# Two token loads issued from ScalarE's program instead of SyncE's, in a two-layer decoder kernel

## The chip, the cores and the metric

The kernel runs on all eight cores of one Trainium2 chip. Each core takes one of eight sequences, 256 tokens of 512 features, with its own copy of all weights; the cores do not talk to each other. The metric is device time in microseconds of the slowest core. A core has TensorE (PE), VectorE (DVE), ScalarE (ACT), GpSimd (POOL), SyncE (SP), which only issues DMAs here, and 16 DMA engines that move data between memory and the core's SBUF.

## What is computed

The reference, cut to its last lines and the two operations that open it:

```python
def _layernorm(x, axis=-1, eps=1e-05):
    m = jnp.mean(x, axis=axis, keepdims=True)
    v = jnp.var(x, axis=axis, keepdims=True)
    return (x - m) / jnp.sqrt(v + eps)

x = x + _L0_attn_ref(_layernorm(x), w_qkv, b_qkv, w_out, b_out)      # causal, 16 heads of 32
x = x + _L0_xattn_ref(_layernorm(x), ctx_2048, ctx_2048)             # attention over features
x = x + _L0_ffn_ref(_layernorm(x), w_gating, w_linear)               # gated MLP, fp8, hidden 2048
x = x + _L1_attn_ref(_layernorm(x), Wq, bq, Wk, bk, Wv, bv, Wo, bo)  # 16 heads of 32
x = x + _L1_xattn_ref(_layernorm(x), ctx_2048, ctx_2048)             # 8 head groups
x = x + _L1_ffn_ref(_layernorm(x), gate_w, w1, w2, w3, sw1, sw2, sw3)  # 8 experts, top 2, and a shared one
```

## The kernel before

Each engine has one program of its own, and semaphores tie the programs together. The six stages (attn0, feature, mlp, attn1, head, experts) follow each other, since each starts with a layernorm over the sum that the one before it left. Within a stage, the order of the steps on PE, ACT and DVE is written out by hand in the table `PLANS` (lines 104 to 196), and each step waits for the semaphores of what it reads. The 256 tokens are two tiles of 128 rows, `m.x[:, 0]` and `m.x[:, 1]`, 256 KB each.

All loads are issued by SP in `load_sync` (lines 470 to 511). Its queue opens with the two token tiles (line 487, `sb_x`), then the first half of the query weights (load 0, part 0), the small `bias_qkv`, the first half of the key weights (load 1, part 0), their second halves, both halves of the value weights, and so on (lines 488 to 500). An attention load is two DMAs of 512 KB, an MLP or expert load two of 768 KB, each into one half of a slot of `sb_stage`. There are four slots. From load 4 on, SP waits before each DMA until the slot's old contents have been converted (lines 479 to 482); up to load 3 it waits for nothing.

Weights come in as float32 and are split into a bf16 upper part, written by ACT (`convert_scalar`, line 441), and a bf16 rest, written by DVE (line 452) or POOL (line 466). In the plans these are the items L plus load plus part: L000 is load 0, part 0.

The opening of attn0, around which everything in this case turns:

- POOL makes the identity matrices (lines 516 to 522). PE waits for them, then issues the plan's "H H k0 T0 T1": 24 matmuls on the identity that only keep it busy (`keep_warm`, line 641), 12 more once the statistics of tile 0 have begun (`warm_in_chain`), and the transposes of the two normalized tiles (line 658).
- DVE waits for tile 0 of the tokens (`norm_statistics`, line 585) and makes its statistics (lines 588, 590, 592), then the same for tile 1. POOL takes the reciprocal root (line 606). DVE normalizes tile 0, then tile 1 (line 599).
- ACT copies the transposed tiles out of PSUM (line 946), and then its plan goes on with the conversions L000 and L010 (line 441), the first query projection out of its bank (P00, line 951), L011 and P01. DVE subtracts (lines 1006, 452, 1010). PE's first projection P00 (line 805) waits for both parts of load 0, part 0.

ACT's first own instruction is a load of its function table (shown at line 946); ahead of the change ACT issues no DMA.

Of the kernel before, what the change touches and what calls it, by code (L numbers as in the profile page):

```python
# [20 lines left out]
NT = S // P  # L21
# [177 lines left out]
def order(phase, engine):  # L199
    return PLANS[phase][engine]  # L200
# [211 lines left out]
def converted(s, n, part):  # L412
    return s.lo[n % SLOTS][part], n // SLOTS + 1


def wait_converted(eng, s, n):
    for part in range(2):
        eng.wait_ge(*converted(s, n, part))
# [15 lines left out]
def convert_scalar(act, nc, m, s, item):  # L434

    n, part = load_half(item)
    whole, there = half_of(m, n, part)
    wait_landed(act, s, n, part)
    if n in s.hi:
        wait_destination(act, s, n)  # L440
        nc.scalar.copy(there[0], whole).then_inc(s.hi[n], 1)  # L441
    else:
        nc.scalar.activation(there[0], whole, ACT.Copy, saturate=False).then_inc(s.lo[n % SLOTS][part], 1)  # L443
# [23 lines left out]
    ins.then_inc(s.lo[n % SLOTS][part], 1)  # L467


def load_sync(sp, m, s, dram, out):  # L470

    xr = dram["x"].rearrange("(i p) d -> i p d", p=P)

    def load(n, parts=range(2)):
        name, at, w = LOADS[n]
        source = dram[name][at[0], at[1]] if name == "attn_w" else dram[name][at]
        for part in parts:

            if n >= SLOTS and w == LOADS[n - SLOTS][2]:
                sp.wait_ge(*converted(s, n - SLOTS, part))  # L480
            elif n >= SLOTS and part == 0:
                wait_converted(sp, s, n - SLOTS)
            half = slice(part * w // 2, (part + 1) * w // 2)
            sp.dma_start(m.stage[:, n % SLOTS, half], source[part]).then_inc(s.w_in[n % SLOTS][part], 16)

    for i in range(NT):
        sp.dma_start(m.x[:, i, :], xr[i]).then_inc(s.x_in[i], 16)
    load(0, [0])
    sp.dma_start(m.bias_qkv[:, :, :], dram["attn_bqkv"]).then_inc(s.bias_qkv_in, 16)
    load(1, [0])  # L490
    for n in range(2):
        load(n, [1])
    load(2)
    sp.dma_start(m.bias_o[:, :, :], dram["attn_bo"].partition_broadcast(P)).then_inc(s.bias_o_in, 16)
    sp.dma_start(m.context[:, :, :], dram["ctx"].rearrange("(i p) d -> p i d", p=P)).then_inc(s.context_in, 16)
    load(3)
    sp.dma_start(m.ct[:, :, :], dram["ctx_t"]).then_inc(s.context_t_in, 16)
    sp.dma_start(m.gate_w[:, :, :], dram["gate_w"]).then_inc(s.gate_w_in, 16)
    for n in range(4, MOE0 + 2):
        load(n)  # L500

    sp.wait_ge(s.sel_ready, 1)
    for part in (1, 2):
        sp.dma_start(m.selreg[part * E:(part + 1) * E, :], m.selreg[0:E, :]).then_inc(s.sel_copied, 16)
    for n in range(MOE0 + 2, len(LOADS)):
        load(n)
    outr = out.rearrange("(i p) d -> i p d", p=P)
    for i in range(NT):
        sp.wait_ge(s.x_done, NT * 5 + i + 1)
        sp.dma_start(outr[i], m.x[:, i, :]).then_inc(s.out_done, 16)  # L510
    sp.wait_ge(s.out_done, 16 * NT)
# [118 lines left out]
def take_tokens(act, nc, m, s, norm, i):  # L630

    bank, _ = summed_in_bank(m, s, norm, i)
    act.wait_ge(s.bn_done, BN_STEPS * (NT * norm + i) + 1)
    nc.scalar.copy(m.x[:, i, :], bank[:, :]).then_inc(s.x_done, 1)
# [29 lines left out]
def numbers(item):  # L664
    return [int(x) for x in item[1:]]
# [270 lines left out]
def attention_scalar(act, nc, m, s, layer):  # L936
    a = Attention(m, s, layer)
    base = a.units

    def fill(item):  # L940
        f, at = Fill(layer, item), numbers(item)
        bank = a.X[f.bank]
        act.wait_ge(s.f_full, f.full)
        if item[0] == "T":
            rows_i = slice(at[0] * P, (at[0] + 1) * P)
            nc.scalar.copy(m.yt_hi[:, :, rows_i], bank[:, :].rearrange("p (c n) -> p c n", c=KC))\
              .then_inc(s.part_hi, 1)
        elif item[0] == "P":
            w, g = at
            act.wait_ge(s.bias_qkv_in, 16)  # L950
            nc.scalar.activation(a.parts[w][0][:, g, :], bank[:, 0:S], ACT.Identity,  # L951
                                 bias=m.bias_qkv[:, layer, w * KC + g:w * KC + g + 1]).then_inc(s.part_hi, 1)

    def take_values(k):
        f = Fill(layer, f"V{k}")
        act.wait_ge(s.f_full, f.full)
        nc.scalar.copy(a.vals[:, k, :], a.X[f.bank][:, :]).then_inc(s.f_free[f.bank], 1)

    def rows(g):
        act.wait_ge(s.mrow_full, base + g + 1)  # L960
        nc.scalar.copy(m.negrow[:, g % 2, :], a.mrow).then_inc(s.negrow_ready, 1)

    def exponentials(g, r):
        if g >= 2:

            act.wait_ge(s.pv_done, base + g - 1)
        act.wait_ge(s.b_full, (base + g) * G + r + 1)
        nc.scalar.activation(a.prob[:, g % 2, r, 0:a.width], a.Y[r][:, 0:a.width], ACT.Exp, scale=a.scale)\  # L968
          .then_inc(s.exp_done, 1)

    def take_sums(g):
        act.wait_ge(s.pv_done, base + g + 1)
        if g >= 2:

            act.wait_ge(s.heads_ready, base + g - 1)
        nc.scalar.copy(a.taken[:, g % 2, :], a.sums[:, :]).then_inc(s.sums_taken, 1)

    def upper_heads(g):
        act.wait_ge(s.heads_ready, base + g + 1)
        nc.scalar.activation(m.heads_hi[:, g, :], a.heads[:, g % 2, :], ACT.Identity,  # L980
                             bias=m.bias_qkv[:, layer, 2 * KC + g:2 * KC + g + 1]).then_inc(s.heads_upper, 1)

    steps = {"R": rows, "E": exponentials, "C": upper_heads, "V": take_values, "D": take_sums,
             "A": lambda i: take_tokens(act, nc, m, s, a.norm + 1, i)}
    for item in order(a.name, "ACT"):
        if item[0] in "TP":
            fill(item)
        elif item[0] == "L":
            convert_scalar(act, nc, m, s, item)
        elif item[0] == "c":  # L990
            context_scalar(act, nc, m, s, *numbers(item))
        else:
            steps[item[0]](*numbers(item))
# [828 lines left out]
def comb_pool(nc, m, s):  # L1822

    nc.gpsimd.memset(Experts(m).comb_t, 0.0).then_inc(s.comb_ready, 1)
# [4 lines left out]
def program(nc, dram, out):  # L1829
    with ExitStack() as ctx:  # L1830
        m, s = Memory(nc, ctx), Signals(nc, ctx)
        with nc.Block() as block:
            @block.sync
            def _(sp):
                load_sync(sp, m, s, dram, out)

            @block.tensor
            def _(pe):
                pe.wait_ge(s.constants, IDENTITY)
                attention_tensor(pe, nc, m, s, 0)  # L1840
                feature_tensor(pe, nc, m, s)
                mlp_tensor(pe, nc, m, s)
                attention_tensor(pe, nc, m, s, 1)
                head_tensor(pe, nc, m, s)
                expert_tensor(pe, nc, m, s)

            @block.scalar
            def _(act):
                attention_scalar(act, nc, m, s, 0)
                feature_scalar(act, nc, m, s)  # L1850
                mlp_scalar(act, nc, m, s)
                attention_scalar(act, nc, m, s, 1)
                head_scalar(act, nc, m, s)
                expert_scalar(act, nc, m, s)

            @block.gpsimd
            def _(pool):
                steps = {
                    "I": identity_pool, "M": masks_pool, "K": ones_pool, "S": selection_pool,
                    "N": norm_pool, "y": hold_pool, "B": bias_pool, "C": context_pool,  # L1860
                }
                for item in order("program", "Pool"):
                    if item[0] == "L":
                        convert_pool(pool, nc, m, s, item)
                    elif item == "G":
                        comb_pool(nc, m, s)
                    else:
                        steps[item[0]](pool, nc, m, s, *numbers(item))

            @block.vector  # L1870
            def _(v):
                attention_vector(v, nc, m, s, 0)
                feature_vector(v, nc, m, s)
                mlp_vector(v, nc, m, s)
                attention_vector(v, nc, m, s, 1)
                head_vector(v, nc, m, s)
                expert_vector(v, nc, m, s)
# [76 lines left out]
```

## Time and profile before

| | us |
|---|---|
| time, median of 3 runs | 340.37 (338.53 to 341.65) |
| time of the profiled execution | 338.13 |
| its span, slowest core (core 2) | 336.4 |
| spans of the eight cores | 330.9 to 336.4 |
| PE busy in core 2's span | 303.0 (90%) |
| DVE, ACT, POOL busy | 211.8, 183.0, 77.6 |

The span goes from a core's first instruction to its last; the time of an execution is a little longer than its slowest core's span, here by 1.7 us. Times in the trace count from the start of the span. "Idle before" is how long an engine stood still ahead of an instruction, and the name behind the arrow is what it waited for. SPq is SP's queue of DMA issues; a DMA's landing is when its semaphore reaches the count that is waited for.

### The profile page before, as it was taken

What the parts mean: (1) busy time and instruction counts of PE and PEld (TensorE: products, weight loads), DVE (VectorE), ACT (ScalarE), POOL (GpSimd) and SP (SyncE); (2) the same over time, 40 slices, a digit from 0 to 9 for tenths busy, and PEclk for the clock granted to TensorE, in tenths of its full rate; (3) what the DMA queues carried; (4) which work ended last, traced back from release to release, by engine and by line L of the source; (5) the groups of instructions that cost most, each with busy time, mean ns of one, the idle gap of its engine ahead of it and who ended that gap; (6) DMA issues with size and microseconds to landing.
All of it is one profiled execution on the core that took longest, in us unless ns stands there. A gap on an engine that the chain in (4) does not pass through costs nothing.

```text
span 336.4 us, 7759 instructions; the slowest of 8 cores (330.9 to 336.4 us)
## 1 busy us (share of the span) xinstructions
PE 303.0 (90%) x3232; PEld 205.9 (61%) x3232; DVE 211.8 (63%) x399; ACT 183.0 (54%) x284; POOL 77.6 (23%) x125
## 2 busy tenths in 40 slices
PE   7996887899995995976999999889999999999996
PEld 6874453545882584544465455578585867867782
DVE  3545266783299445257868777685976776853463
ACT  2548875455997633447453775623565545535520
POOL 5277800101300784291010000000000000048400
PEclk9999999999996999899999999999999999999999
DMA  5999998106680006909000000007285564700001
GB/s 161 338 312 280 295 314 280 61 34 199 240 249 0 2 2 245 305 21 357 18 0 2 2 2 2 4 0 289 88 283 188 188 229 150 283 0 0 3 2 62
DMA packets 10131, 46.15 MB, mean 137 GB/s; under 512 B 1376, under 2 KB 1392, under 8 KB 10096
## 3 DMA queue, kind: packets, MB, share of 16 engines
q1 hardware_dynamic: 10096, 45.65, 40.8%
q8 instruction: 26, 0.43, 0.5%
q14 instruction: 9, 0.07, 0.1%
HBM read 45.12 MB, written 0.52 MB: 136 GB/s over the span
## 4 chain that ended last, share of the span: by engine, by line
PE 71%; DVE 15%; ACT 8%; issue 3%; DMA 1%; POOL 1%; DVEq 0%; ACTq 0%
PE bank L1651 14%; PE bank L1670 11%; PE bank L1656 7%; PE bank L805 4%; PE bank L901 4%; PE bank L817 3%; PE bank L1409 3%; PE bank L1266 3%; PE bank L1453 3%; PE bank L641 3%; PE bank L920 2%; DVE sb_bn L588 2%; PE bank L810 2%; PE bank L835 2%; PE bank L1137 2%
## 5 line engine op out<-in xcount | busy, mean ns | idle before, releaser
L466 POOL TENSOR_TENSOR sb_wreg<-sb_stage,sb_wreg 128x256 bf16<-128x256 f32 (+1 forms) x64 | 43.4, 712 | 116.4 <-ACT sb_wreg L441 115.7
L441 ACT CAST sb_wreg<-sb_stage 128x1024 bf16<-128x1024 f32 (+1 forms) x28 | 34.0, 1232 | 7.2 <-PE bank L1670 6.3
L641 PE MATMUL bank<-sb_ident 128*128 128x128 bf16 x468 | 32.6, 231 | 4.1 <-DVE sb_bn L588 2.1
L641 PEld LDWEIGHTS bank<-sb_ident 128*128 128x128 bf16 x468 | 30.0, 104 | 7.7 <-DVE sb_bn L588 2.7
L606 POOL TENSOR_TENSOR sb_rstd<-sb_var,sb_neghalf 128x1 f32<-128x1 f32 x12 | 8.2, 683 | 109.3 <-DVE sb_var L592 109.3
L1651 PE MATMUL bank<-sb_yhi_reg,sb_freg 128*128 128x256 bf16 x256 | 33.2, 273 | 0.0
L1651 PEld LDWEIGHTS bank<-sb_yhi_reg,sb_freg 128*128 128x128 bf16 x256 | 24.8, 98 | 4.3 <-issue 0.4
L452 DVE TENSOR_TENSOR sb_freg<-sb_stage,sb_freg 128x1536 bf16<-128x1536 f32 x12 | 20.9, 1754 | 7.2 <-ACT sb_freg L441 7.2
L1507 DVE TENSOR_REDUCE sb_rowmax<-bank 128x1 f32<-128x512 f32 x32 | 20.7, 686 | 6.9 <-PE bank L1409 6.0
L1723 ACT CAST sb_work<-sb_work 128x256 bf16<-128x256 f32 (+1 forms) x28 | 11.0, 402 | 23.8 <-DVE sb_work L1800 21.0
L1651 PE MATMUL bank<-sb_yhi_reg,sb_wreg 128*128 128x256 bf16 x184 | 23.8, 273 | 0.0
L441 ACT CAST sb_freg<-sb_stage 128x1536 bf16<-128x1536 f32 x16 | 23.0, 1468 | 0.0
L1716 ACT ACTIVATE sb_work<-bank 128x256 f32<-128x256 f32 (+1 forms) x28 | 10.6, 381 | 21.5 <-PE bank L1656 21.4
L1670 PE MATMUL bank<-sb_freg,sb_work 128*128 128x512 bf16 x96 | 21.7, 379 | 0.0
L805 PE MATMUL bank<-sb_yhi_reg,sb_wreg 128*128 128x256 bf16 x128 | 17.9, 286 | 4.0 <-DVE sb_rowmax L1022 1.6
L443 ACT ACTIVATE sb_freg<-sb_stage 128x1536 fp8e4<-128x1536 f32 x14 | 20.3, 1485 | 1.4 <-DMA sb_stage<-mlp_w 1.4
L452 DVE TENSOR_TENSOR sb_wreg<-sb_stage,sb_wreg 128x1536 bf16<-128x1536 f32 (+1 forms) x12 | 19.9, 1663 | 0.3 <-ACT sb_wreg L441 0.3
L1651 PEld LDWEIGHTS bank<-sb_yhi_reg,sb_wreg 128*128 128x128 bf16 x184 | 18.0, 98 | 3.4
L1480 ACT ACTIVATE sb_work<-bank 128x512 f32<-128x512 f32 x32 | 16.5, 604 | 6.2 <-PE bank L1438 6.2
L1656 PE MATMUL bank<-sb_ylo_reg,sb_freg 128*128 128x256 bf16 x128 | 19.2, 273 | 0.0
L968 ACT ACTIVATE sb_work<-bank 128x384 f32<-128x384 f32 (+1 forms) x32 | 15.9, 548 | 4.8 <-PE bank L883 4.7
L1010 DVE SCALAR_TENSOR_TENSOR sb_split<-bank,sb_bias_qkv,sb_split 128x256 bf16<-128x256 f32 x16 | 7.6, 482 | 16.2 <-ACT sb_split L951 16.2
(192 smaller groups left out, 619.5 us busy)
## 6 DMA issues: line engine op xcount, KB each, us to landing
sb_stage<-moe_w SPq DMA_DIRECT2D x28, 768.0 KB, 6.2
sb_stage<-mlp_w SPq DMA_DIRECT2D x16, 768.0 KB, 9.1
sb_stage<-attn_w SPq DMA_DIRECT2D x16, 512.0 KB, 8.2
sb_x<-x SPq DMA_DIRECT2D x2, 256.0 KB, 3.1
sb_bias_o<-attn_bo SPq DMA_DIRECT2D x1, 512.0 KB, 12.0
sb_context<-ctx SPq DMA_DIRECT2D x1, 512.0 KB, 12.6
sb_ct<-ctx_t SPq DMA_DIRECT2D x1, 512.0 KB, 15.2
out<-sb_x SPq DMA_DIRECT2D x2, 256.0 KB, 2.1
```

The source lines that it names most:

```text
L441: nc.scalar.copy(there[0], whole).then_inc(s.hi[n], 1)
L443: nc.scalar.activation(there[0], whole, ACT.Copy, saturate=False).then_inc(s.lo[n % SLOTS][part], 1)
L452: nc.vector.tensor_tensor(there[1], whole, there[0], ALU.subtract).then_inc(s.lo[n % SLOTS][part], 1)
L466: ins = nc.gpsimd.tensor_tensor(there[1][:, at], whole[:, at], there[0][:, at], ALU.subtract)
L641: nc.tensor.matmul(bank[:, 0:P], m.ident16[:, :], m.ident16[:, :], start=True, stop=True)
L805: nc.tensor.matmul(bank[:, 0:S], stat[:, c, :], m.yt_hi[:, c, :], start=(c == 0 and n == 0), stop=False)
L968: nc.scalar.activation(a.prob[:, g % 2, r, 0:a.width], a.Y[r][:, 0:a.width], ACT.Exp, scale=a.scale)\
L1480: nc.scalar.activation(h.prob[:, v % 2, kk, r, :], h.B[r][:, :], ACT.Exp, scale=h.scale).then_inc(s.h_exp, 1)
L1507: nc.vector.tensor_reduce(m.rowmax[:, part % 2, at % 8:at % 8 + 1], h.A[at % 3][:, :], AX.X, ALU.max)\
L1651: nc.tensor.matmul(bank[t % 2][:, 0:S], w[which][:, c, :], m.yt_hi[:, c, :], start=(c == 0 and k == 0), stop=False)
L1656: ins = nc.tensor.matmul(bank[t % 2][:, 0:S], w_hi[which][:, c, :], m.yt_lo[:, c, :], start=False, stop=(c == KC - 1))
L1670: ins = nc.tensor.matmul(x.O[i][:, :], hid[t % 4][units, rows], w3[w][units, :], start=(t == 0 and k == 0), stop=(t == TILES - 1 and k == 2))
```

## The change

The two token loads leave SP's program and become the first thing in ACT's. The semaphores (`s.x_in`) and the transfers themselves stay as they are. SP's queue now opens with load 0, part 0.

```diff
+def load_tokens(act, m, s, dram):
+
+    xr = dram["x"].rearrange("(i p) d -> i p d", p=P)
+    for i in range(NT):
+        act.dma_start(m.x[:, i, :], xr[i]).then_inc(s.x_in[i], 16)
+
+
 def load_sync(sp, m, s, dram, out):
-
-    xr = dram["x"].rearrange("(i p) d -> i p d", p=P)
...
-    for i in range(NT):
-        sp.dma_start(m.x[:, i, :], xr[i]).then_inc(s.x_in[i], 16)
     load(0, [0])
     sp.dma_start(m.bias_qkv[:, :, :], dram["attn_bqkv"]).then_inc(s.bias_qkv_in, 16)
     load(1, [0])
...
             @block.scalar
             def _(act):
+                load_tokens(act, m, s, dram)
                 attention_scalar(act, nc, m, s, 0)
```

What stands in SP's program from its outset, before the change (`sb_x` are the tokens, `sb_stage` the slots for weights):

```order
L1833 UNCONDITIONAL_BRANCH
L487 DMA sb_x<-x 128x512 x2
L484 DMA sb_stage<-attn_w 128x1024
L489 DMA sb_bias_qkv<-attn_bqkv 128x24
L484 DMA sb_stage<-attn_w 128x1024 x5
L494 DMA sb_bias_o<-attn_bo 128x1024
```

and after it:

```order
L1836 UNCONDITIONAL_BRANCH
L489 DMA sb_stage<-attn_w 128x1024
L492 DMA sb_bias_qkv<-attn_bqkv 128x24
L489 DMA sb_stage<-attn_w 128x1024 x5
L497 DMA sb_bias_o<-attn_bo 128x1024
```

Every DMA of SP has moved up by two places; their order among themselves is the same. ACT's program from its outset, before:

```order
L1847 UNCONDITIONAL_BRANCH
L946 ACT_TABLE_LOAD
L946 CAST sb_yhi_reg<-bank 128x4x128 x2
L441 CAST sb_wreg<-sb_stage 128x1024 x2
L951 ACTIVATE sb_split<-bank,sb_bias_qkv 128x256
```

and after:

```order
L1850 UNCONDITIONAL_BRANCH
L474 DMA sb_x<-x 128x512 x2
L949 ACT_TABLE_LOAD
L949 CAST sb_yhi_reg<-bank 128x4x128 x2
L441 CAST sb_wreg<-sb_stage 128x1024 x2
L954 ACTIVATE sb_split<-bank,sb_bias_qkv 128x256
```

The two token DMAs stand ahead of the table load; all that follows on ACT is unchanged, three lines further down in the file. The programs of PE, DVE and POOL have the same instructions in the same order.

## Rows read from the trace of the kernel before

**Rows 1.** Share of the chain that ended last, by engine, whole span.
```profile
PE 71%; DVE 15%; ACT 8%; issue 3%; DMA 1%; POOL 1%; DVEq 0%; ACTq 0%
```

**Rows 2.** Chain that ended last, opening: start us, us, what.
```profile
0.81 3.15 DMA sb_x<-x
...
3.98 0.70 DVE sb_bn L588
...
5.08 0.61 DVE sb_bn L588
...
6.09 0.46 DVE sb_y L599
...
6.59 2.12 PE bank L658 x8
8.74 0.58 ACT sb_yhi_reg L946
9.32 0.95 ACT sb_wreg L441
```

**Rows 3.** Timeline, core 2, opening: start us, us, engine, instruction [idle before <-releaser].
```profile
0.80 1.28 ACT L946 ACT_TABLE_LOAD   x1 [0.80 <-PEq L1947]
...
0.81 0.86 SPq L487 DMA_DIRECT2D sb_x<-x  x2
...
1.71 0.43 SPq L484 DMA_DIRECT2D sb_stage<-attn_w  x1
...
2.65 3.83 SPq L484 DMA_DIRECT2D sb_stage<-attn_w  x5
...
5.00 0.69 DVE L588 BATCH_NORM_STATS2 sb_bn<-sb_x 128x6 f32<-128x512 f32 x1
...
7.75 0.58 ACT L946 CAST sb_yhi_reg<-bank 128x512 bf16<-128x512 f32 x1 [5.66 <-PE bank L658]
...
9.22 1.05 ACT L441 CAST sb_wreg<-sb_stage 128x1024 bf16<-128x1024 f32 x1
...
10.76 1.04 ACT L441 CAST sb_wreg<-sb_stage 128x1024 bf16<-128x1024 f32 x1 [0.49 <-DMA sb_stage<-attn_w]
...
13.10 0.47 ACT L951 ACTIVATE sb_split<-bank,sb_bias_qkv 128x256 bf16<-128x256 f32 x1 [1.30 <-PE bank L810]
...
15.67 0.47 ACT L951 ACTIVATE sb_split<-bank,sb_bias_qkv 128x256 bf16<-128x256 f32 x1 [0.62 <-PE bank L810]
```

**Rows 4.** Line 487, the two token loads, core 2.
```profile
L487 SPq DMA_DIRECT2D sb_x<-x x2: 387/400/412, 0.8 to 1.3; - x2
...
DMA to landing us min/median/max: 3.0/3.1/3.1
```

**Rows 5.** Line 484 from 1.6 to 1.9 us: load 0, part 0, core 2.
```profile
DMA to landing us min/median/max: 6.9/6.9/6.9
```

**Rows 6.** Stretches, core 2: us, busy by engine, PE clock, DMA share, GB/s.
```profile
2.50:3.00 0.50, 0.50 (x7) 0.50 (x6) 0.00 (x0) 0.00 (x0) 0.43 (x2) 1.00 1.05 406
3.00:3.50 0.50, 0.50 (x8) 0.50 (x6) 0.00 (x0) 0.00 (x0) 0.50 (x2) 1.00 1.00 369
3.50:4.00 0.50, 0.50 (x8) 0.50 (x6) 0.02 (x1) 0.00 (x0) 0.50 (x5) 1.00 0.54 115
4.00:4.50 0.50, 0.50 (x7) 0.45 (x5) 0.50 (x1) 0.00 (x0) 0.29 (x9) 1.00 0.43 16
```

**Rows 7.** The same view in the MLP stage.
```profile
100.00:104.00 4.00, 0.52 (x5) 0.22 (x3) 4.00 (x9) 2.66 (x3) 0.00 (x0) 0.94 0.09 38
104.00:108.00 4.00, 3.58 (x9) 1.31 (x10) 3.93 (x9) 3.52 (x5) 0.00 (x0) 0.50 0.00 0
```

**Rows 8.** Spans and mean granted clock of two cores.
```profile
core 1: 330.9 us, clock 0.995
core 2: 336.4 us, clock 0.984
```

## The prediction
> **What bounds the kernel now.** I read the chain that ended last first. By engine it is PE 71%, DVE 15%, ACT 8% and only 1% DMA [rows 1]; 1% of 336.4 us is about 3.4 us, and the opening of the chain says which DMA that is: the wait for the first token tile, 0.81 to 3.96 us [rows 2]. So once the tokens are there, the end is set by computing, and the reader is to see two things. A delay of the tokens moves all that follows. Weights that come earlier move nothing, unless a step on the chain waited for them.
>
> From the tokens the chain runs through the statistics of both tiles, the normalization, the transposes, ACT's copy and ACT's conversion of the first weights at 9.32 us [rows 2]. The timeline of the opening then tells which of these waited for what. SP issues the two token loads at 0.81 us in 0.86 us, so load 0, part 0 goes out at 1.71 [rows 3]. ACT starts its table load at 0.80 us, the moment SP starts to issue: both are released together. The token loads land 3.0 and 3.1 us after their issues at 0.8 and 1.3 us, that is near 4.0 and 4.3 [rows 4]. Load 0, part 0 lands 6.9 us after its issue, at 8.6 [rows 5], 0.6 us ahead of the conversion that reads it (9.22) [rows 3]. The one weight wait that ACT has right behind it is 0.49 us ahead of the next conversion (10.76), and it costs nothing: ACT is done at 11.8 and then stands idle for another 1.30 us until PE has filled a bank [rows 3].
>
> **The change, part by part.**
>
> *The tokens' issue.* Two DMA issues of 0.40 us each leave SP and come to ACT. Issued by SP they started at 0.81 us; ACT was free at 0.80 [rows 3]. I take the same start and the same 0.4 us for one, so the issue itself gains nothing and loses nothing: 0.0 us. The trace of before has no DMA issued by ACT; the nearest rows are SP's, 0.387 to 0.412 us [rows 4].
>
> *The table load.* It now stands behind the two issues, and so starts at about 0.80 + 0.86 = 1.66 and ends at 1.66 + 1.28 = 2.94 us. ACT then waits for its first copy at 7.75, with 5.66 us of idle time before it [rows 3]. 0.86 of 5.66 us: nothing. If that cover were gone the price would be 0.86 us.
>
> *The weights.* Every DMA of SP goes out up to 1.71 - 0.81 = 0.90 us earlier. Load 0, part 0 would land at 7.7 instead of 8.6, but its reader comes only at 9.22, so it gives 0. The next weights could save ACT 0.49 us at 10.76, which only lengthens its idle time of 1.30 us behind them. Later weights are worth as little: at 15.67 ACT again waits 0.62 us for PE, not for a load [rows 3], and no piece of the chain behind 3.96 us is a DMA that weighs [rows 1, 2]. The head start also shrinks: five issues that would take 5 x 0.43 = 2.2 us took 3.83 [rows 3], so SP was held back there by what it issues to. Sum of this part on the path: 0.0 us, and at best some tenths.
>
> *The tokens' transfer.* This is the term that decides. Before, the tokens were alone at the head of one queue: 0.52 MB moved at 406 and 369 GB/s, mean 388 [rows 6]. Now load 0, part 0 is issued at the same moment from the other program, 0.52 MB more, of which nothing is needed before 9 us. How the DMA engines divide themselves between two issuers is not in this trace, so I bound it by three cases:
>
> - They don't hinder each other: 0.0 us.
> - Equal shares in bytes. Tile 0 (0.262 MB) lands when 0.524 MB have moved: 0.262 / 0.388 = 0.68 us later. Both tiles are in when 1.05 MB have moved, so tile 1 is 1.35 us later, at 5.65. Its statistics ran at 5.00 [rows 3], behind those of tile 0, and now run at 5.68 anyway. So all that follows is 0.68 us later.
> - Turns by row, and a row of weights (1024 float32) is twice a row of tokens (512). The tokens get a third: tile 0 comes 1.35 us later and tile 1 2.70 us later, at 7.0, so its statistics move from 5.00 to 7.0: 2.0 us.
>
> I take the middle case, +0.7 us, because in the rows from 2.5 to 3.5 us the tokens already use all that the engines give (share 1.05 and 1.00) [rows 6]: what is added there is taken from somebody. Both ends, 0 and 2.0, stay for the range; a small gain of 0.3 stays below nothing.
>
> The Trainium skill bears on this ("DMA: Bandwidth & Descriptors", section "Issuing engines are not separate DMA queues"): DMAs started by different engines run on the same 16 DMA engines and interleave, and a second issuer saves only the issuing time. That speaks against the change: by the rule it trades 0.9 us of issue time that nobody on the chain waits for against a shared transfer that the chain does wait for, the +0.7; without it the sum would be 0. That SP's and ACT's loads interleave is shown by no row here, as ACT issues none.
>
> *Sum.* Tokens' issue 0.0, table load 0.0, weights 0.0, tokens' transfer +0.7. Nothing behind takes it back, since the chain holds no later wait for a DMA that would absorb it [rows 1]; from load 4 on, SP itself waits for conversions, which move along with everything. The profiled execution took 338.13 us (span 336.4 and 1.7 around it): 338.8 after. The median of the three runs is 340.37, which is 2.2 above it, so the forecast for the median is 340.37 + 0.7 = 341.1 us.
>
> **The rivals.**
>
> *A: nothing happens to the tokens* (340.4 us, or 340.1 with a few tenths from weights). For it: right after the tokens the engines move almost nothing, 115 and 16 GB/s from 3.5 to 4.5 us at a share of 0.54 and 0.43 [rows 6], although load 0, part 0 was issued at 1.71. The first weights seem slow to get going. If that time is a wait in memory that doesn't hold up the engine, it would now lie beside the tokens, and these would pass freely. Against it: the share shows the engines as half busy even in that stretch.
>
> *B: the slow start of the weights stands in the tokens' way* (slower). The same rows read the other way. One mechanism: packets of load 0, part 0 get in between those of the tokens on each engine, and each keeps it occupied longer than its bytes would. Price: the third case, +2.0 us, 342.4 us; with the dead time of 1 us from 3.5 to 4.5 fully ahead of tile 1, +3.0, 343.4. It decides from the point where tile 1 lands later than 5.0 us plus tile 0's own delay. Against it: a DMA queued first does not lose its place, and ACT issues as early as SP.
>
> *C: ACT issues late.* If the loads went out only behind the table load, the tokens would be 1.28 us later [rows 3], and with SP's weights then wholly ahead of them, +1.35 more at most: +1.3 to +2.6 us, 341.7 to 343.0. The order of ACT's program speaks against it.
>
> *D: PE's clock falls in the opening.* PE has 36 matmuls on the identity ready while it waits; with later tokens it stands idle for 0.7 to 2 us more. In the MLP stage four microseconds with PE busy for only 0.52 of 4.00 ended at a granted clock of 0.94, and the next four had 0.50, which is 1.2 instead of 2.4 GHz [rows 7]. If that came at 7 us, four microseconds of projections would take about eight: +4 us on top of 0.7, 345.1 us, slower than 1%. Against it: the clock stays at 1.00 in all rows of the opening [rows 6], with PE idle before 2 us.
>
> *E: the change gives a gain of its own* (339.8 us). Cores whose conversions wait longer for weights than core 2's might save up to half a microsecond. Against it: core 2 is the slowest, and nothing on its chain waits for weights.
>
> **How the numbers follow.** Forecast +0.7: 0.40. A: 0.30. B: 0.14. C: 0.06. D: 0.03. E: 0.07. All but D lie within 1% (3.4 us, about what a measurement of this kernel can tell from no change). Wider than any of these terms is the spread of the kernel itself: its three runs differ by 3.1 us, and cores 1 and 2 of one execution by 5.5 at mean clocks of 0.995 and 0.984 [rows 8]. The cases reach from -0.6 to +3.0; half of the runs' spread, 1.5 us, goes on each end, a little less where both would have to come together: 338.6 to 343.6. For the same reason a small part of the cases in the middle is given to both sides: faster by over 1% 0.04, within 1% 0.89, slower by over 1% 0.07.
>
> **What would show it.** In the changed profile ACT's queue should issue two token loads at about 0.8 and 1.3 us, and SP's first weights at 0.8. The steps are right if the token loads land 3.6 to 4.5 us after their issues, the first statistics start at about 4.7, the first transposes at 7.3 and ACT's first weight conversion at 9.9 with no wait for it, the table load being over by 3.0. Statistics at 4.0 as before would be rival A; the second tile's at 6.5 or later, rival B; an issue at 2 us, rival C; a granted clock under 1.00 before 20 us, rival D. The prediction is wrong in its main point if the tokens land as early as before, or if a wait for a weight load turns out to be on the chain.

## The result, and the profile after

| | before | after |
|---|---|---|
| median of 21 runs | 338.51 us | 341.71 us |
| ratio | 1 | 1.0098, 95% interval 1.0073 to 1.0123 |
| span of the slowest core in the profile | 336.4 us (core 2) | 339.4 us (core 1) |
| median span of the eight cores | 332.85 us | 336.0 us |

The medians are over all 21 executions; the ratio leaves out those in which some cores show a lower granted clock than the others and the time is longer by a per cent or more. The changed kernel is slower by 1.0%, about 3.3 us. The forecast was +0.7 us: the right direction, and a fifth of the size. The time forecast, 341.1 us, comes within 0.6 us of the 341.71 measured, and that is luck: it started from the median of three runs, 340.37 us, while 21 runs have 338.51, and this 1.9 us too much hid most of the 2.6 us by which the change was priced too low.

The timeline of the changed kernel's opening, on its slowest core, answers to the one of before [rows 3]. ACTq is ACT's queue of DMA issues:

```profile
0.80 0.89 ACTq L474 DMA_DIRECT2D sb_x<-x  x2
...
0.81 0.38 SPq L489 DMA_DIRECT2D sb_stage<-attn_w  x1
...
1.72 1.28 ACT L949 ACT_TABLE_LOAD   x1 [1.72 <-PEq L1951]
...
7.13 0.69 DVE L591 BATCH_NORM_STATS2 sb_bn<-sb_x 128x6 f32<-128x512 f32 x1 [7.13 <-DMA sb_x<-x]
...
7.88 0.84 PE L644 MATMUL bank<-sb_ident 128*128 128x128 bf16 x12 [3.15 <-DVE sb_bn L591]
...
10.63 0.69 DVE L591 BATCH_NORM_STATS2 sb_bn<-sb_x 128x6 f32<-128x512 f32 x1 [2.40 <-DMA sb_x<-x]
...
12.23 2.10 PE L661 MATMUL bank<-sb_ident,sb_y 128*128 128x128 f32 x8 [3.51 <-DVE sb_y L602]
...
14.86 1.99 ACT L441 CAST sb_wreg<-sb_stage 128x1024 bf16<-128x1024 f32 x2
```

Both loads go out at 0.80 and 0.81 us, as meant. But the statistics of tile 0 wait until 7.13 us instead of 3.98, and those of tile 1 until 10.63 instead of 5.00 [rows 2, 3]. The conversion of the first weights comes at 14.86 instead of 9.22 and waits for no load. The view of the tokens' own instructions, same core, has the landing times, to be held against 3.0 and 3.1 before [rows 4]:

```profile
L474 ACTq DMA_DIRECT2D sb_x<-x x2: 407/429/451, 0.8 to 1.2; - x2
...
DMA to landing us min/median/max: 6.3/7.8/9.4
```

Load 0, part 0, on the same core, landed at 0.8 + 6.1 = 6.9 us, against 8.6 on the slowest core before [rows 5], and nobody was waiting for it:

```profile
DMA to landing us min/median/max: 6.1/6.1/6.1
```

The chain that ended last, opening of the same core, now begins with the second tile, not the first; the wait is 9.37 us where it was 3.15 [rows 2]:

```profile
1.24 9.37 DMA sb_x<-x
...
10.63 0.70 DVE sb_bn L591
```

The stretches answer to [rows 6]. In the two half microseconds in which the tokens alone moved at 406 and 369 GB/s, tokens and weights together now move half to two thirds of that:

```profile
2.50:3.00 0.50, 0.50 (x7) 0.50 (x6) 0.00 (x0) 0.50 (x1) 0.43 (x2) 1.00 0.68 213
3.00:3.50 0.50, 0.50 (x8) 0.50 (x6) 0.00 (x0) 0.00 (x1) 0.50 (x2) 1.00 1.13 258
```

**Where the time stayed.** I read when certain instructions start on each of the eight cores of one profile, and took the median:

| median of 8 cores, us | before | after | difference |
|---|---|---|---|
| statistics of tile 0 | 3.9 | 6.4 | +2.5 |
| statistics of tile 1 | 5.0 | 8.1 | +3.1 |
| first normalization, attn0 | 6.0 | 9.1 | +3.1 |
| first normalization, feature | 64.5 | 67.6 | +3.1 |
| first normalization, attn1 | 116.3 | 119.4 | +3.1 |
| first normalization, head | 169.2 | 172.3 | +3.1 |
| span | 332.85 | 336.0 | +3.1 |

In this pair of profiles the delay of the opening is carried to the end unchanged, and it is as large as the whole result. The interval of the ratio, 2.5 to 4.2 us, leaves room for a part more or less.

### The profile page after: what moved, and what is told of

It is laid out like the page before. It is cut to its first block, busy times and chain, and to the rows that moved or that the text cites. A ratio compares the mean times of both kernels' runs of the same rounds, so it can differ in the third digit from the quotient of the medians.

```text
span 339.4 us, 7759 instructions; the slowest of 8 cores (333.7 to 339.4 us)
## 1 busy us (share of the span) xinstructions
PE 298.9 (88%) x3232; PEld 203.8 (60%) x3232; DVE 212.0 (62%) x399; ACT 182.9 (54%) x284; POOL 78.2 (23%) x125
## 4 chain that ended last, share of the span: by engine, by line
PE 69%; DVE 15%; ACT 8%; issue 4%; DMA 3%; POOL 1%; ACTq 0%; DVEq 0%
PE bank L1654 14%; PE bank L1673 11%; PE bank L1659 7%; PE bank L808 4%; PE bank L904 4%; PE bank L820 3%; PE bank L1412 3%; PE bank L1456 3%; DMA sb_x<-x 3%; PE bank L644 3%; PE bank L1269 2%; PE bank L923 2%; PE bank L813 2%; PE bank L838 2%; DVE sb_bn L591 2%
## 5 line engine op out<-in xcount | busy, mean ns | idle before, releaser
L466 POOL TENSOR_TENSOR sb_wreg<-sb_stage,sb_wreg 128x256 bf16<-128x256 f32 (+1 forms) x64 | 44.4, 728 | 115.9 <-ACT sb_wreg L441 115.2
L644 PE MATMUL bank<-sb_ident 128*128 128x128 bf16 x468 | 31.4, 227 | 7.2 <-DVE sb_bn L591 5.2
L644 PEld LDWEIGHTS bank<-sb_ident 128*128 128x128 bf16 x468 | 29.0, 102 | 10.8 <-DVE sb_bn L591 5.9
L1654 PE MATMUL bank<-sb_yhi_reg,sb_wreg 128*128 128x256 bf16 x184 | 23.9, 273 | 0.0
L1719 ACT ACTIVATE sb_work<-bank 128x256 f32<-128x256 f32 (+1 forms) x28 | 10.6, 382 | 21.2 <-PE bank L1659 21.1
L808 PE MATMUL bank<-sb_yhi_reg,sb_wreg 128*128 128x256 bf16 x128 | 16.6, 272 | 4.6 <-DVE sb_rowmax L1025 1.6
L1483 ACT ACTIVATE sb_work<-bank 128x512 f32<-128x512 f32 x32 | 16.5, 603 | 6.2 <-PE bank L1441 6.2
L1797 DVE TENSOR_TENSOR sb_work<-sb_work,bank 128x256 f32<-128x256 f32 x22 | 9.2, 417 | 13.2 <-ACT sb_work L1719 13.2
```

The source lines that it names most:

```text
L466: ins = nc.gpsimd.tensor_tensor(there[1][:, at], whole[:, at], there[0][:, at], ALU.subtract)
L644: nc.tensor.matmul(bank[:, 0:P], m.ident16[:, :], m.ident16[:, :], start=True, stop=True)
L808: nc.tensor.matmul(bank[:, 0:S], stat[:, c, :], m.yt_hi[:, c, :], start=(c == 0 and n == 0), stop=False)
L1483: nc.scalar.activation(h.prob[:, v % 2, kk, r, :], h.B[r][:, :], ACT.Exp, scale=h.scale).then_inc(s.h_exp, 1)
L1654: nc.tensor.matmul(bank[t % 2][:, 0:S], w[which][:, c, :], m.yt_hi[:, c, :], start=(c == 0 and k == 0), stop=False)
```

## The experiments

Times "at" are medians over the eight cores of the profiled execution. Ratios are against runs of the kernel before on the same chip. Theory S, shared engines: packets of SP's loads stand between those of the tokens. Theory Q: a load issued by ACT is slow by itself.

### The tokens alone, still issued by ACT: e1_sp_waits

```diff
@@ load_sync of the changed kernel
+    for i in range(NT):
+        sp.wait_ge(s.x_in[i], 16)
     load(0, [0])
```

> The changed kernel, but SP issues nothing until both token tiles have landed. Shared engines (theory S: the tokens are late because packets of SP's loads stand between theirs): tokens land 3.0 to 3.3 us after their issue as in the kernel before, first normalization at 6.0 us on all cores; load 0, part 0 then goes out at about 4.4 and lands near 8 to 9, so the first conversion is late by 0 to 1 us; time within 0.5% of the kernel before. Queue (theory Q: a load issued by ACT is slow by itself): tokens still land 5 to 8 us after their issue, first normalization at 8 us or later, and the time is over 1% above before.

Ratio 0.9996 (0.9955 to 1.0038). Statistics of tile 0 at 3.6 us, of tile 1 at 4.6, first normalization at 5.6: 0.4 us earlier than in the kernel before. The slowest core (7), the latest of the eight:

```profile
4.26 0.69 DVE L593 BATCH_NORM_STATS2 sb_bn<-sb_x 128x6 f32<-128x512 f32 x1 [4.26 <-DMA sb_x<-x]
4.96 0.39 SPq L489 DMA_DIRECT2D sb_stage<-attn_w  x1
5.28 0.68 DVE L593 BATCH_NORM_STATS2 sb_bn<-sb_x 128x6 f32<-128x512 f32 x1
...
9.50 1.05 ACT L441 CAST sb_wreg<-sb_stage 128x1024 bf16<-128x1024 f32 x1
```

Theory Q falls: issued by ACT and left alone, the tokens are as fast as ever. The weights went out 2.5 to 3.4 us later than before, and the time is that of before; the lead in the opening (0.4 us) had turned into 1.3 us of delay by the second stage (65.8 instead of 64.5), less than the ratio resolves. The trace has a cause for it: in the first 60 us ACT waits 4.7 to 8.3 us per core for weight loads, where it waited 2.0 to 3.8 in the kernel before, and on all eight cores the chain that ended last holds, in this stretch, a wait for an attention weight; in the kernel before none of them has one there. Core 7:

```profile
7.28 13.86 DMA sb_stage<-attn_w
```

### Issuers swapped: e2_swapped

```diff
@@ kernel before; ACT's program opens with
+    act.dma_start(m.stage[:, 0, 0:w], dram["attn_w"][0, 0][0]).then_inc(s.w_in[0][0], 16)
@@ load_sync: the tokens as before, then
-    load(0, [0])
```

> The kernel before, but load 0, part 0 is issued by ACT at its outset, the tokens by SP as before. S: the same two transfers compete, only the issuers are swapped, and behind the tokens SP's next loads wait their turn; tokens land 0.7 to 2 us later than before (4.0 to 5.0 us after issue), time +0.2 to +0.6%. Q: the tokens land as before (3.1 us), load 0, part 0 is late (over 7 us after its issue), time within 0.3% unless the first conversion waits.

Ratio 1.0062 (1.0022 to 1.0102). Statistics at 6.7 and 8.0 us, first normalization at 9.0, the same as in the changed kernel, although SP issues the tokens first, exactly as before. On the slowest core:

```profile
L492 SPq DMA_DIRECT2D sb_x<-x x2: 387/398/410, 0.8 to 1.3; - x2
...
DMA to landing us min/median/max: 6.4/6.7/6.9
```

So it matters that a large load is put beside the tokens from another queue, not whose queue it is. The delay was larger than S expected here: 2.8 us on tile 0, not 0.7 to 2.

### How much of it is the one load: e3_one_load

```diff
@@ load_sync of the changed kernel
     load(0, [0])
+    for i in range(NT):
+        sp.wait_ge(s.x_in[i], 16)
     sp.dma_start(m.bias_qkv[:, :, :], dram["attn_bqkv"]).then_inc(s.bias_qkv_in, 16)
```

> The changed kernel, but behind load 0, part 0 SP waits for both token tiles. It tells how much of the delay is this one load (the 0.5 MB that the prediction counted) and how much the five further loads and the bias that SP pushes in behind it. If it is the one load: tokens land as late as in the changed kernel (medians near 5.8 and 6.9 us after issue). If it is the flood behind it: tokens land 0.7 to 1.4 us later than in the kernel before (3.8 to 4.5 us after issue) and the time is within 0.4% of it. Q expects no difference to the changed kernel.

Ratio 1.0089 (1.0048 to 1.0130). Statistics at 6.5 and 7.5 us. Tile 0 is as late with this one load beside it as with six; the further ones cost tile 1 another 0.6 us (8.1). Slowest core (0), both tiles landing within 0.1 us of the same wait:

```profile
L474 ACTq DMA_DIRECT2D sb_x<-x x2: 404/430/457, 0.8 to 1.2; - x2
...
DMA to landing us min/median/max: 5.8/5.9/5.9
```

### A head start of 0.9 us: e4_small_first

```diff
@@ load_sync of the changed kernel
-    load(0, [0])
     sp.dma_start(m.bias_qkv[:, :, :], dram["attn_bqkv"]).then_inc(s.bias_qkv_in, 16)
+    sp.dma_start(m.gate_w[:, :, :], dram["gate_w"]).then_inc(s.gate_w_in, 16)
+    load(0, [0])
     load(1, [0])
...
-    sp.dma_start(m.gate_w[:, :, :], dram["gate_w"]).then_inc(s.gate_w_in, 16)
```

> The changed kernel, but SP opens with its two small loads (bias_qkv 12 KB, gate_w 16 KB), so load 0, part 0 goes out at about 1.7 us as in the kernel before, 0.9 us behind the first tokens, though in the other queue. If the head start is what mattered (the place in one queue being worth no more than the time it gives): tokens land within 0.5 us of before and the time is that of before. If only the place in the same queue protects the tokens (S in its strict form, each engine takes turns between queues): the second tile still lands at least 1.5 us later than before and the first normalization is at 7.5 us or later.

Ratio 1.0051 (1.0009 to 1.0093). Statistics of tile 0 at 3.9 us, as before; of tile 1 at 5.7, 0.7 late; first normalization at 6.8. Core 6, the slowest:

```profile
3.82 0.69 DVE L591 BATCH_NORM_STATS2 sb_bn<-sb_x 128x6 f32<-128x512 f32 x1 [3.82 <-DMA sb_x<-x]
6.17 0.69 DVE L591 BATCH_NORM_STATS2 sb_bn<-sb_x 128x6 f32<-128x512 f32 x1 [1.25 <-DMA sb_x<-x]
```

In between the two expectations. The head start protects the first tile, and takes 2.4 of the 3.1 us of delay from the second. The kernel before gives load 0, part 0 the same start, 0.9 us behind the tokens, but in their queue, and has tile 1 at 5.0: the place in the one queue is worth 0.7 us to it. Tile 0 is as early as before with both small loads beside it.

### What it depends on: four other loads beside the tokens

Four kernels put something else beside the tokens; each ran once, so the starts of the statistics are compared and not the times. e5_short_rows: the context, 512 KB in 256 rows of 2 KB.

```diff
@@ load_sync of the changed kernel
+    sp.dma_start(m.context[:, :, :], dram["ctx"].rearrange("(i p) d -> p i d", p=P)).then_inc(s.context_in, 16)
+    for i in range(NT):
+        sp.wait_ge(s.x_in[i], 16)
     load(0, [0])
...
-    sp.dma_start(m.context[:, :, :], dram["ctx"].rearrange("(i p) d -> p i d", p=P)).then_inc(s.context_in, 16)
```

> The changed kernel, but the one load that SP issues beside the tokens is the context (the same 512 KB, in rows of 2 KB like the tokens' own, from another tensor) instead of load 0, part 0; then SP waits for the tokens. If the length of the rows decides (turns by row: the long rows of the weights take two thirds): tokens land earlier than in e3_one_load, tile 0's statistics start at 4.6 to 5.4 us instead of 6.5. If it is the amount that decides, or the weights' memory is not special: as in e3_one_load, 6.0 to 6.9 us.

e8_half_load: half of the columns of load 0, part 0; e10_half_rows and e11_quarter_rows: its first 64 and 32 partitions.

```diff
@@ load_sync of the changed kernel; e8_half_load
+    first = dram["attn_w"][0, 0][0]
+    sp.dma_start(m.stage[:, 0, 0:512], first[:, 0:512]).then_inc(s.first_in, 16)
@@ the same place; e10_half_rows (e11_quarter_rows with 32 for 64), w = 1024
+    sp.dma_start(m.stage[0:64, 0, 0:w], first[0:64]).then_inc(s.first_in, 16)
@@ all three: wait for both tokens and s.first_in, then load the rest of load 0, part 0
```

> The changed kernel, but SP issues only half of load 0, part 0 beside the tokens (512 of its 1024 columns, 256 KB), waits for the tokens and for it, and then loads the other half. If the delay goes with the bytes that compete: tile 0's statistics move from 3.6 us (alone) by half of what the whole load cost, to about 5.0 us (4.7 to 5.4). If it is a fixed price for anything in the other queue: 6.0 us or later.

> Beside the tokens SP issues the first 64 partitions of load 0, part 0: 256 KB as in e8_half_load, but 64 rows of 4 KB instead of 128 rows of 2 KB; the rest follows once tokens and this half have landed. If the tokens take turns with the rows of the other queue, whatever these hold (theory R): half the rows cost half, tile 0's statistics at 4.7 to 5.5 us. If it is a price for having a big load in the other queue at the outset (theory O): 6.2 us or later, as with the whole load and with half its columns.

> The same with the first 32 partitions, 32 rows of 4 KB, 128 KB. Theory R: tile 0's statistics at 4.1 to 4.8 us. Theory O: still 6.0 us or later.

| beside the tokens | statistics of tile 0 at (the eight cores) | of tile 1 at |
|---|---|---|
| nothing (e1) | 3.6 (3.5 to 4.3) | 4.6 |
| 32 rows of 4 KB, 128 KB (e11) | 4.2 (3.8 to 4.6) | 5.2 |
| 64 rows of 4 KB, 256 KB (e10) | 4.0 (3.8 to 4.7) | 6.3 |
| 128 rows of 2 KB, 256 KB (e8) | 6.6 (4.9 to 7.0) | 7.6 |
| 128 rows of 4 KB, 512 KB (e3) | 6.5 (5.4 to 7.5) | 7.5 |
| 256 rows of 2 KB, 512 KB, context (e5) | 5.4 (4.3 to 6.4) | 7.8 |

Core 3 of e8_half_load and of e10_half_rows, with the same 256 KB beside the tokens; first e8_half_load:

```profile
L475 ACTq DMA_DIRECT2D sb_x<-x x2: 412/434/457, 0.8 to 1.2; - x2
...
DMA to landing us min/median/max: 6.2/6.2/6.3
```

and e10_half_rows:

```profile
L475 ACTq DMA_DIRECT2D sb_x<-x x2: 382/415/448, 0.8 to 1.2; - x2
...
DMA to landing us min/median/max: 3.2/4.0/4.7
```

The context in its short rows left tile 0 at 5.4 us, at the edge of what the length of the rows was to give, on cores as far apart as those of e3 and e8, and tile 1 later than any. So the length of the rows alone doesn't decide either; whether it is a part of tile 0's time stays open.

Bytes don't decide: halving them by columns changed nothing (6.6 against 6.5 us), halving them by rows took 2.5 of tile 0's 2.9 us of delay away and 1.2 of tile 1's 2.9. The number of rows beside the tokens orders the table for tile 1 (5.2, 6.3, 7.6, 7.5, 7.8) up to 128 rows, with nothing more to come from 256. That fits theory R, turns by row, better than O, a price for any big load; but not its numbers. R gave tile 0 4.1 to 4.8 us for 32 rows, which held (4.2), but 4.7 to 5.5 us for 64, where it was at 4.0, and the context's 256 rows did not make it later than 128. The partial loads also write to fewer partitions (64 and 32 of 128), which these kernels don't tell apart from fewer rows. So what counts is most likely the rows or the partitions that the other load covers, and the exact rule stays open.

### Behind the load in one queue: e9_one_queue

```diff
@@ load_sync of the kernel before
+    load(0, [0])
     for i in range(NT):
         sp.dma_start(m.x[:, i, :], xr[i]).then_inc(s.x_in[i], 16)
-    load(0, [0])
```

> The kernel before, but SP issues load 0, part 0 ahead of the tokens, in its one queue; ACT issues nothing. It bounds what sharing does: here the tokens certainly stand behind the whole load. If two queues share fairly, tokens land later here than in the changed kernel: tile 0's statistics at 7.0 us or later, time +1.0 to +1.6%. If two queues gave the tokens nothing better than the place behind the load, the statistics start at 6.2 to 6.8 us as in e3_one_load, and the time is as in the changed kernel, +0.7 to +1.2%.

Ratio 1.0067 (1.0019 to 1.0115). Statistics at 6.5 and 7.8 us, first normalization at 8.8; in the changed kernel 6.4, 8.1 and 9.1. The second expectation held: issued side by side, the tokens fare no better than wholly behind the load. Core 3:

```profile
6.87 0.69 DVE L588 BATCH_NORM_STATS2 sb_bn<-sb_x 128x6 f32<-128x512 f32 x1 [6.87 <-DMA sb_x<-x]
```

### One tile from each queue: e7_split

```diff
@@ load_tokens of the changed kernel: tile 1 alone; SP opens with tile 0
-    for i in range(NT):
-        act.dma_start(m.x[:, i, :], xr[i]).then_inc(s.x_in[i], 16)
+    act.dma_start(m.x[:, 1, :], xr[1]).then_inc(s.x_in[1], 16)
...
+    sp.dma_start(m.x[:, 0, :], xr[0]).then_inc(s.x_in[0], 16)
     load(0, [0])
```

> Tile 0 is issued by SP ahead of everything, tile 1 by ACT at the same moment; SP's load 0, part 0 follows at 1.25 us. Shared engines: tile 1 competes with tile 0 and then with the weights; tile 0's statistics at 4.2 to 5.0 us, tile 1 lands at 5 to 6.5 us, first normalization at 6.3 to 7.5 us instead of 6.0, time +0.1 to +0.5%. If the earlier issue of tile 1 is worth more than the sharing costs, the first normalization is at 5.7 us or earlier and the time 0.1% under before.

Ratio 1.0006 (0.9959 to 1.0053): by the slowest core no gain and no measurable loss. The core in the middle of the eight (the median of their spans, and its median over the same executions) does show a loss, 335.2 us against 334.0. The first normalization is at 7.6 us (median). That median hides two groups. Cores 1, 3, 5 and 7 have the statistics of tile 0 at 4.6 to 4.8 us, cores 0, 2, 4 and 6 at 6.4 to 6.7. Core 5, then core 6:

```profile
4.66 0.69 DVE L592 BATCH_NORM_STATS2 sb_bn<-sb_x 128x6 f32<-128x512 f32 x1 [4.66 <-DMA sb_x<-x]
```

```profile
6.51 0.69 DVE L592 BATCH_NORM_STATS2 sb_bn<-sb_x 128x6 f32<-128x512 f32 x1 [6.51 <-DMA sb_x<-x]
```

### More matmuls while PE waits: e6_warm

In the changed kernel the granted clock fell in the opening on two of eight cores. The slowest core:

```profile
0.00:10.00 10.00, 3.59 (x36) 3.15 (x36) 1.03 (x3) 1.28 (x1) 3.80 (x24) 0.94 0.69 189
10.00:20.00 10.00, 6.44 (x58) 5.62 (x59) 5.39 (x10) 4.32 (x6) 0.79 (x1) 0.72 1.02 366
```

PE had stood idle for 3.15 us, and for most of a microsecond been busy, before the clock fell; the idle 3.51 us lie within the slow stretch (0.50, which is 1.2 instead of 2.4 GHz, from 10 to 14 us). The length of the idle time alone doesn't tell the cores apart: core 3 fell after 2.21 us of it, core 2 had 3.28 us and stayed at 1.00, and in e1_sp_waits, with the tokens early (3.67 us), core 0 fell too (0.91 over the first 20 us). e6_warm gives it something to do:

```diff
@@ PLANS["attn0"]["PE"] of the changed kernel
-H H k0 T0 T1 H H P00
+H H H H k0 H T0 T1 H H P00
```

> The changed kernel with 36 more matmuls on the identity in PE's opening (24 ahead of the statistics of tile 0, 12 behind), so that PE stands idle less while the tokens are late. If a fallen clock in the opening (granted 0.83 and 0.91 in the first 20 us on two of the eight cores) is a part of the loss: the clock there is 1.00 on all cores and the time comes 0.2 to 0.5% under the changed kernel's, +0.5 to +0.8% over before. If the loss is the late tokens alone: time as the changed kernel, +0.8 to +1.2%.

Ratio 0.9985 (0.9952 to 1.0018): level with the kernel before, beyond what either theory expected. That is the slowest core; the middle one of the eight is at 335.0 us against 333.6 in the kernel before, still 1.4 late, while the slowest lies only 1.8 above it and lay 3.6 above. The tokens are as late as in the changed kernel (6.4 and 8.1 us, first normalization at 9.1), and the mean clock of the first 20 us still fell on one core. But the stretch from there to the second stage takes 56.8 us instead of 58.6. These 1.8 us, taken from the 3.1 of the late tokens, leave 1.3, about what the middle core shows. That stretch took 58.6 us in the kernel before as well, with the clock at 1.00 on all cores up to 60 us. So something other than the clock was gained, and the timeline of PE shows what. In the kernel before, core 2, late in attn0:

```profile
51.83 0.39 PE L901 MATMUL bank<-sb_work,sb_ones 128*32 128x128 f32 x5
53.92 0.41 PE L901 MATMUL bank<-sb_work,sb_ones 128*32 128x128 f32 x3 [1.70 <-issue]
54.26 1.98 PE L627 MATMUL bank<-sb_x,sb_ident 128*128 128x512 f32 x4
```

In the middle of a row of 32 like matmuls, always ahead of the last three, PE stops for 0.87 to 1.70 us on seven of eight cores and waits for nothing that the profile shows. In the changed kernel it does so on five cores (0.87 to 1.97), in e6_warm on none. In the chain of the kernel before, core 6, it is a piece of its own:

```profile
50.41 1.42 PE bank L901 x29
51.83 1.42 issue
53.25 0.41 PE bank L901 x3
```

### The same in the kernel before: e12_moved_fetch

Theory W: PE kept busy. Theory F: 36 more matmuls ahead move what follows in PE's program, and the stall comes from where in the program one is, not from what is computed there.

```diff
@@ kernel before
+def small_steps(nc, m, bank, count=18):
+    for _ in range(count):
+        nc.tensor.matmul(bank[0:HD, 0:HD], m.ident16[:, 0:HD], m.ident16[:, 0:HD], start=True, stop=True)
...
-H H k0 T0 T1 H H P00
+H H x k0 T0 T1 H H P00
...
     def scores(g):
+        if layer == 0 and g == KC - 1:
+            wait_taken(item, 0)
+            wait_reduced(item, 0)
+            small_steps(nc, m, a.X[0])
```

> The kernel before (tokens by SP), with 36 small matmuls (32 columns, result unused) added to PE's program: 18 behind the first 24 in the opening, 18 in the idle time ahead of the last scores of attn0, where PE waits about 1 us for ACT. It asks whether e6_warm gained because PE stays busy in the opening (theory W), or because 36 more matmuls move everything behind them in PE's program, so that the stall that the trace calls 'issue' inside the third value product (0.9 to 1.7 us on seven of eight cores of the kernel before, on none of e6_warm) no longer falls there (theory F). F: no such stall on any core, the stage from the first to the second normalization takes 56.5 to 57.5 us instead of 58.6, time 0.2 to 0.5% under the kernel before. W: the stall is still there on most cores and the time is that of before within 0.2%.

Ratio 0.9928 (0.9902 to 0.9954), 335.74 us against 337.78: faster than both kernels. No core has the stall. Core 6, the slowest, the same place:

```profile
52.53 1.44 PE bank L911 x32
53.97 1.91 PE bank L627 x4
```

The first normalization is at 6.0 us as in the kernel before, the second stage begins at 63.0 instead of 64.5, so the stretch takes 57.0 us; both expectations of F held, and the time gained a little more than expected: 2.4 us by the ratio. The middle core of the eight gained 1.6 us (332.1 against 333.7), as the 1.5 us at the second stage say; the rest is in how far the slowest core lies above it. The added matmuls cost next to nothing, since they lie where PE waits:

```profile
42.55 0.61 PE L647 MATMUL bank<-sb_ident 128*32 128x32 bf16 x18
43.60 0.68 PE L845 MATMUL bank<-sb_split 32*128 32x128 bf16 x24 [0.43 <-ACT sb_work L969]
```

That the stall depends on the length of the program ahead of it is shown. That it is the fetching of PE's next instructions is argued, and the traces bear it out in time. The page of the profile lists a queue "instruction" with 26 packets and 0.43 MB, 16.5 KB each. On core 6 of the kernel before, one of them moves between 50.75 and 51.00 us, and PE goes on at 53.25:

```profile
q8 instruction: 1, 0.02, 22.0%
```

On each of the twelve cores that stall, in the kernel before and the changed one, PE goes on 2.3 to 2.7 us after the quarter of a microsecond in which such a packet begins to move. The cores without a stall had their packet more than 4 us before they came to the same matmuls: core 1 of the kernel before at 47.00 us, three cores of the changed kernel at 44.25 to 49.25, all eight of e12_moved_fetch at 45.5 to 47.0. So the stall looks like a block of instructions that arrives too late. The profile doesn't say whose instructions the queue carries. The Trainium skill describes such a mechanism ("Runtime: NRT & Kernel Launch", section "Instruction fetch mechanics"): each sequencer fetches its program in blocks through a DMA queue of its own while it runs the current block, and the cost is mostly hidden. Here, by the rows above, it was not hidden on seven cores of eight, if this is what they show.

## Why the prediction was right or wrong

- **The bound.** Right. The slowest core's chain holds no later DMA wait that takes the delay back, and +3.1 us of the opening arrives at the end as +3.1.
- **The tokens' issue** (0.0) and **the table load** (nothing). Right: issued at 0.80, 0.4 us each, the load of the table at 1.72 to 3.00, long before ACT's first copy. Rival C (ACT issues late) did not happen.
- **The weights** (0.0). Right: the head start was there (issued at 0.81, landed 1.2 to 2.9 us earlier, core by core), and it gained nothing that can be seen. It doesn't hold the other way round: e1_sp_waits issues them 2.5 to 3.4 us later than before, and there weight loads stood on the chain of every core.
- **The tokens' transfer** (+0.68). This is the term that was mis-sized. It measured +2.5 us on tile 0's statistics and +3.1 on tile 1's and on all that follows. The choice that failed was "equal shares in bytes": e8_half_load put half the bytes beside the tokens and the delay stayed, and in e3_one_load tile 0 landed no earlier than the load of twice its size. The premise behind it, that the engines' 388 GB/s would simply be divided, failed too: with two large loads at once the cores moved 183 to 230 GB/s from 2.5 to 3.0 us (means over the cores of e2, e3, e5, e6, e7, e8 and the changed kernel), against 350 to 368 in the kernels where the tokens had the engines to themselves or all loads stood in one queue (before, e1, e9). With 64 rows in the other queue (e10) it was still 356, with 32 rows (e11) 246. Why the rate falls was not tried, and the delay does not follow it: in e9 it did not fall and the tokens behind the load were as late, in e11 it fell and tile 0 was only 0.6 us late. The third case of the prediction, turns by row with +2.0, was the nearest of the three and too small as well.
- **The shared engines.** The premise that loads of two issuers get in each other's way was borne out: the tokens are late with a large load beside them, whoever issues which (the changed kernel, e2), and early without (e1). The price came out at more than four times what I had worked out for it from the rows. The Trainium skill ("DMA: Bandwidth & Descriptors", section "Issuing engines are not separate DMA queues") says that DMAs of different issuers interleave on the same engines and that a second issuer saves only issuing time; this case agrees that it gains no more, and shows a loss of 3.1 us.
- **Rival A** (nothing happens) fell with the first profile. **Rival B** was right that the load stands in the tokens' way for longer than its bytes take, and its own sign, tile 1's statistics at 6.5 us or later, came (7.2 to 10.6 over the cores). Its second price, +3.0, was the size measured, but that is luck as far as is known: it adds 1 us of dead time to turns by row with rows twice as long, but e8_half_load has rows of the tokens' own length and the same delay on tile 0, and in the changed kernel the cores move 185 GB/s or more, on average, in every half microsecond from 2.5 to 6.0 us, so no dead time is to be seen. I had given it 0.14 because "a DMA queued first does not lose its place"; but a load of the other queue takes no place behind it: in e2_swapped the tokens were as late as in e9_one_queue, wholly behind the load. **Rival D** (the clock) occurred in a small way: on cores 1 and 3 the mean clock of the first 20 us was 0.83 and 0.91. It can be no more than a part on those cores; the median of the eight cores is explained without it. That the late tokens brought it is not shown, as e1_sp_waits has one such core too. **Rival E** had no sign.
- **What it said would show it wrong.** It named 3.6 to 4.5 us from issue to landing; they were 4.8 to 9.4 over the eight cores.

## What to carry to other kernels

A second DMA queue is no shortcut past the first: what the start of a kernel waits for goes first in the one queue, and other large loads follow it there. Holding them back until it had landed gained 0.4 us here, and by the second stage more than that was lost again, with waits for late weights on every core's chain. Ask of an "earlier issue" whose data comes later for it; here a head start of 0.9 us, which nothing on the chain needed, cost 3.1 us of the wait that all else stands behind. And when an engine stops in the middle of like instructions for nothing that the profile shows, try moving the place in the program before explaining the instructions. Look at the middle core of the eight beside the slowest, too: in e6_warm and e7_split it shows a delay that the time of the kernel hides.

## What the runs showed of the hardware that I had not expected

- Beside a 512 KB load from another queue (e3), a 256 KB load that alone (e1) takes about 2.9 us from issue to landing takes about 5.7, and half of the competing bytes in as many rows (e8) costs the same, 5.8.
- With one token tile in each queue, the odd cores had tile 0's statistics at 4.6 to 4.8 us and the even ones at 6.4 to 6.7. In the changed kernel too, one core of each pair (0 and 1, 2 and 3, and so on) is 0.9 to 1.1 us behind the other (6.10 and 7.13, 6.18 and 7.25, 5.64 and 6.62, 5.71 and 6.63), but that distance is not a fixed one: in e6_warm, with the same loads, it is 0.2 to 2.8 us. These are single executions, and the cause was not tried.
- 36 small matmuls whose results nobody uses made this kernel 0.7% faster, by ending a stall of PE of 0.87 to 1.70 us inside a row of like matmuls, and on the twelve cores that had such a stall it ended 2.3 to 2.7 us after a packet of the queue "instruction".
